# Two embedding gathers of the third token chunk moved from POOL's opening into its stream of products

## The chip, the cores and the metric

The kernel runs on one core of one Trainium2 chip. The metric is the device time of one execution in microseconds (us). A core has five instruction streams, called here as the profile calls them: PE (matrix products), DVE (vector engine), ACT (activations and evacuations), POOL (GpSimd) and SP (which only issues DMAs). Each stream is executed in its own order; streams meet only at semaphores.

## The reference, cut to what matters

Two sequences of 1024 tokens, 256 channels. An embedding row is gathered for each token from a table of 50257 rows, a domain-dependent low-rank correction is added, and then a one-layer block follows: layer norm, a linear recurrence over time in place of attention (16 heads, a state of 16x16 each), an output projection, a second layer norm and a projection with weights and activations rounded to 8-bit steps.

```python
base = emb_table[token_ids]; dom = domain_map[token_ids]
out = base
for d in range(n_domains):
    out = out + 0.1 * corr_d(base) * (dom == d)
...
state = retention * state + Gamma * einsum('bhi,bhj->bhij', v_t, k_t)
y_t = einsum('bhij,bhj->bhi', W_static + state, q_t)
...
h = h + y @ out_w.T + out_b
h = h + quantised_linear(layernorm(h))
```

## The kernel before, in words

The 2048 tokens are cut into four chunks ("items" 0 to 3) of 512 tokens: 128 partitions by four tokens each. A table row with its domain number is 257 words; one gather (L401, an indirect DMA issued by POOL) fetches 128 of them, one per partition, so a chunk takes four gathers. `gathers c.h` in a calendar stands for the two gathers of half `h` of chunk `c`.

The recurrence is cut into 64 units per pair of chunks and runs in groups of four units; there are eight groups per chunk and 32 in all. For group g the work passes through the engines like this:

- SP: `rows_v(g)` brings the v rows, replicated over the partitions, into `vg` (L373).
- POOL: two products `uu <- vg, kk` (L473), one for each half of `kk`. Group g owns the products 2g and 2g+1, counted from 0. They count up `s_u`. Before the first of the two POOL waits for its `vg` rows and for PE to have combined group g-3, because `uu` has three buffers.
- PE: `combine(g)` (L1137) waits for both products of the group, `s_u >= 2(g+1)`, and contracts them into `w_ps`.
- DVE: `scan(g)` (L892), then the products `zz` (L909, L923).
- PE: `collect` (L1157) eleven slots after the combine of the same group.

Beside this, each chunk passes through its own preparation: `base_t` (PE transposes of the gathered rows, L959, which wait for the gathers), `domain` (ACT), `dom`, `expand`, `corr` (PE), layer norm (DVE and ACT), `xhat_t`, then the projections `v`, `k`, `q` (L1005 and L1019).

The order in which these parts stand among the groups is written out by hand in five strings, one per engine (L60 to L111). An entry `24: gathers 2.1` means: in slot 24. A slot is one unit of the recurrence, four slots are one group, and slot -1 is the opening, before the first group. On POOL each even slot first issues its product and then whatever the calendar names for the slot. So what stands at slot 12 comes behind product 6, the first of group 3, and ahead of product 7, the second of group 3.

Who reads the gathers of chunk 2: PE's `base_t 2.0` at slot 31, and ACT's `domain 2` at slot 32. Who reads those of chunk 1: `base_t 1.0` in the opening of PE, ahead of `q 0.1`, and `base_t 1.1` at slot 2.

Of the kernel before, what the change touches and what calls it, by code (L numbers as in the profile page):

```python
# [104 lines left out]
    copy_k 3.0, read_k 3.0; 28: copy_v 3.1, store 1.0; 29: store 1.1; 32: store 2.0, store 2.1, store 3.0, store 3.1  # L105
"""
POOL_CALENDAR = """
    -1: gathers 0.1, gathers 0.0, decays 0.0, gathers 2.0, gathers 1.0, gathers 1.1; 19: after 0.1; 24: gathers 2.1;
    26: gathers 3.0; 30: gathers 3.1; 67: bias 0.0; 74: out 0.0, out 0.1; 99: bias 1.0; 106: out 1.0, out 1.1; 124:
    assist 3.0; 126: assist 3.1, assist 3.2; 127: bias 2.0, out 2.0, out 2.1, bias 3.0, bias 3.1, out 3.0  # L110
"""  # L111
# [1154 lines left out]
```

## Time and profile before

| | us |
|---|---|
| median of three runs | 250.55 (250.49 to 251.88) |
| the profiled execution, its own time | 249.17 |
| its span, first to last instruction | 247.3 |
| mean granted clock of TensorE over the span | 0.982 of full speed |

The profile belongs to one execution. Its time exceeds its span by 1.87 us, which lies ahead of the first and behind the last instruction. Times within it are counted from the start of the span. In a row of a timeline the first number is the start, the second the time from the start of the first instruction to the end of the last; what stands in brackets is the idle time of that engine just before, and what ended it.

### The profile page before, as it was taken

To read this page: it belongs to the slowest core of one execution; us is meant where nothing else is said; L and a number is where in the kernel's file an instruction comes from. 1 tells how busy PE (TensorE), PEld (TensorE's weight loads), DVE (VectorE), ACT (ScalarE), POOL (GpSimd) and SP (SyncE) were. 2 spreads that over 40 slices of the span, in tenths; PEclk is the share of its full clock that TensorE was granted. 3 is DMA by queue.
4 is the path that set the end of the run, shared out by engine and by line. 5 is a ranking of instruction groups with operands and counts; after the bars stand their busy time and mean duration, and the time that the engine had idled before them with its cause. 6 is when DMAs were issued, how large, how long until landed. Compare 5 with 4: busy or idle time off the path is not lost.

```text
span 247.3 us, 7702 instructions
## 1 busy us (share of the span) xinstructions
PE 218.7 (88%) x3202; PEld 159.0 (64%) x3202; DVE 192.3 (78%) x385; ACT 108.0 (44%) x272; POOL 195.1 (79%) x104
## 2 busy tenths in 40 slices
PE   4999986998889999999989999999895996498871
PEld 4889643776557586685856876858563684266760
DVE  1058894598956986898799978897989996988593
ACT  6405665135422221888840218898400237700250
POOL 5970019999999999998599999565999999879232
PEclk9999999999999999999999999999999999889995
DMA  5594127411053931101460260014331700000202
GB/s 155 123 257 152 44 75 209 147 45 42 8 146 90 269 83 53 46 1 45 143 196 9 59 200 3 0 44 124 97 128 54 203 3 4 1 3 3 85 0 85
DMA packets 19442, 21.24 MB, mean 86 GB/s; under 512 B 2416, under 2 KB 13904, under 8 KB 19408
## 3 DMA queue, kind: packets, MB, share of 16 engines
q1 hardware_dynamic: 18640, 18.65, 25.4%
q0 software_dynamic: 768, 2.11, 3.3%
q8 instruction: 25, 0.41, 0.7%
q14 instruction: 9, 0.07, 0.1%
HBM read 14.98 MB, written 5.77 MB: 84 GB/s over the span
## 4 chain that ended last, share of the span: by engine, by line
PE 62%; DVE 12%; issue 9%; ACT 7%; DMA 5%; POOL 4%; DVEq 0%; POOLq 0%; ACTq 0%
PE y_ps L1157 10%; PE scr L1005 10%; PE w_ps L1137 9%; PE scr L1019 5%; PE scr L1034 4%; PE scr L982 4%; PE scr L995 4%; PE scr L959 4%; PE y_ps L1148 2%; PE scr L1072 2%; PE scr L1058 2%; PE scr L1086 2%; POOL uu L473 2%; DMA v_far<-v_sb 2%; DMA vg<-v_far 1%
## 5 line engine op out<-in xcount | busy, mean ns | idle before, releaser
L473 POOL TENSOR_TENSOR uu<-vg,kk 128x1024 f32<-128x1024 f32 x64 | 149.9, 2381 | 29.5 <-DMA vg<-v_far 20.4
L923 DVE TENSOR_TENSOR zz<-e_hg,q_ps 128x1524 f32<-128x1524 f32 x29 | 50.1, 1728 | 0.0
L892 DVE TENSOR_TENSOR_SCAN e_hg<-decay,w_ps 128x512 f32<-128x512 f32 x32 | 39.0, 1218 | 10.3 <-PE w_ps L1137 9.8
L1137 PE MATMUL w_ps<-uu,comb 128*32 128x128 f32 x1024 | 34.9, 275 | 1.5 <-POOL uu L473 1.1
L1137 PEld LDWEIGHTS w_ps<-uu,comb 128*32 128x32 f32 x1024 | 27.2, 110 | 9.2 <-issue 7.3
L1157 PE MATMUL y_ps<-zz,coll 128*32 128x128 f32 x768 | 28.2, 280 | 3.8 <-DVE zz L923 3.0
L1157 PEld LDWEIGHTS y_ps<-zz,coll 128*32 128x32 f32 x768 | 19.9, 111 | 17.8 <-issue 8.7
L553 ACT ACTIVATE junk<-tok_dom 128x256 bf16<-128x256 f32 x24 | 9.7, 407 | 28.4 <-DVE tok_dom L690 28.4
L909 DVE TENSOR_TENSOR zz<-e_hg,q_ps 128x512 f32<-128x512 f32 x32 | 21.7, 679 | 0.0
L401 POOL DMA_INDIRECT tok_dom<-in_table,ids_sb x16 | 15.5, 969 | 6.2 <-issue 3.5
L690 DVE TENSOR_TENSOR tok_dom<-scr,tok_dom 128x512 f32<-128x512 f32 x16 | 11.0, 689 | 8.7 <-PE scr L995 4.4
L1005 PE MATMUL scr<-act_t,wv 128*128 128x512 f32 x32 | 15.8, 616 | 1.9 <-ACT kk L536 1.1
L1019 PEld LDWEIGHTS scr<-act_t,wk 128*32 128x32 f32 x512 | 13.9, 110 | 5.3 <-issue 4.6
L1019 PE MATMUL scr<-act_t,wk 128*32 128x128 f32 x512 | 16.5, 274 | 0.8 <-issue 0.7
L544 ACT ACTIVATE y_t<-y_ps 128x512 f32<-128x512 f32 x8 | 4.7, 590 | 27.4 <-PE y_ps L1157 27.4
L1005 PE MATMUL scr<-act_t,wq 128*128 128x512 f32 x32 | 15.6, 611 | 0.9 <-ACT kk L536 0.9
L1099 PE MATMUL y_ps<-idf 128*128 128x128 f32 x98 | 13.3, 297 | 3.2 <-DMA idf<-in_ident 3.2
L1157 PE MATMUL y_ps<-zz,sely 128*32 128x128 f32 x256 | 13.3, 279 | 2.9 <-DVE zz L909 2.8
L995 PE MATMUL scr<-wproj,mid_t 128*128 128x256 f32 x64 | 15.3, 385 | 0.0
L982 PE MATMUL scr<-emb_t,wexp 128*128 128x256 f32 x64 | 14.7, 383 | 0.3 <-ACT dom_row L646 0.3
L1099 PEld LDWEIGHTS y_ps<-idf 128*128 128x128 f32 x98 | 12.9, 213 | 3.2 <-DMA idf<-in_ident 3.2
L681 DVE SCALAR_TENSOR_TENSOR mid_t<-dom_row,domcol,scr 128x256 f32<-128x256 f32 x16 | 7.0, 476 | 9.7 <-issue 7.6
(126 smaller groups left out, 378.1 us busy)
## 6 DMA issues: line engine op xcount, KB each, us to landing
vg<-v_far SPq DMA_DIRECT2D x32, 256.0 KB, 3.9
v_far<-v_sb SPq DMA_DIRECT2D x8, 256.0 KB, 3.8
out_h<-tok_dom SPq DMA_DIRECT2D x8, 256.0 KB, 2.1
k_far<-kk SPq DMA_DIRECT2D x12, 128.0 KB
k_sb<-k_far SPq DMA_DIRECT2D x4, 384.0 KB, 3.3
wexp<-in_w_exp SPq DMA_DIRECT2D x1, 256.0 KB
tok_dom<-in_table,ids_sb POOLq DMA_INDIRECT x16, 5.2
wproj<-in_w_proj SPq DMA_DIRECT2D x1, 256.0 KB
```

The costliest lines, as they stand in the source:

```text
L401: pool.indirect_dma_start(tok_dom[:, TT * c + t, :], None, table, ix).then_inc(s_base[c][t // 2], 16)
L473: pool.tensor_tensor(uu[:, g % NU, two], v_of.to_broadcast(shape), k_of.to_broadcast(shape), ALU.mult).then_inc(s_u, 1)
L892: dve.tensor_tensor_scan(states(g).rearrange("p a m -> p (a m)"), decay[:, NA * n:NA * (n + 1)].rearrange("p a m -> p (a m)"), w.rearrange ...
L909: dve.tensor_tensor(zz[:, g % NZ, :, BLK - 1], states(g), q3, ALU.mult).then_inc(s_z, 1)
L923: dve.tensor_tensor(z, e.to_broadcast(shape), q.to_broadcast(shape), ALU.mult).then_inc(s_z, 1)
L982: last = pe.matmul(scr_two[bank][:, e, :], wexp[:, k_, P * e:P * e + P], emb_t[:, k_, T // 2 * h:T // 2 * (h + 1)], start=(k_ == 0), stop= ...
L995: last = pe.matmul(scr_two[bank][:, i, :], mid_t[:, k_, P * t:P * t + P], wproj[:, k_, :], start=(k_ == 0), stop=(k_ == KD - 1))
L1005: last = pe.matmul(scr[:, bank, :], weight[:, k_, P * hg:P * hg + P], act_t[:, k_, :], start=(k_ == 0), stop=(k_ == KD - 1))
L1019: last = pe.matmul(scr[32 * o:32 * o + 32, bank, MB * hp:MB * (hp + 1)], wk[:, k_, w_of], act_t[:, k_, MB * o:MB * (o + 1)], start=(k_ == ...
L1099: pe.matmul(bank[:, 0:P], idf[:], idf[:], start=True, stop=True)
L1137: last = pe.matmul(w_ps[32 * hp:32 * hp + 32, g % NW, a], comb[:, NA * n + a, hp], uu[:, g % NU, hp, a], start=True, stop=True, skip_group ...
L1157: last = pe.matmul(y_ps[32 * a:32 * a + 32, MB * o:MB * (o + 1)], w_of, zz[:, g % NZ, a, o], start=False, stop=True, skip_group_check=True)
```

## The change

In POOL's calendar the entry `gathers 2.0` leaves the opening, where it stood ahead of the four gathers of chunk 1, and is put at slot 12. Nothing else is changed.

```diff
 POOL_CALENDAR = """
-    -1: gathers 0.1, gathers 0.0, decays 0.0, gathers 2.0, gathers 1.0, gathers 1.1; 19: after 0.1; 24: gathers 2.1;
+    -1: gathers 0.1, gathers 0.0, decays 0.0, gathers 1.0, gathers 1.1; 12: gathers 2.0; 19: after 0.1; 24: gathers 2.1;
```

POOL's instructions around both places, from the copy of the decay factors in the opening on, before (-) and now (+). L401 is a gather, L473 a product:

```order
 L453 MEMSET decay 128x32
 L455 COPY decay<-ret_pow 128x32x127
-L401 DMA tok_dom<-in_table,ids_sb 128x257 x6
+L401 DMA tok_dom<-in_table,ids_sb 128x257 x4
 L473 ISA
-L473 TENSOR_TENSOR uu<-vg,kk 128x1024 x13
+L473 TENSOR_TENSOR uu<-vg,kk 128x1024 x7
+L401 DMA tok_dom<-in_table,ids_sb 128x257 x2
+L473 TENSOR_TENSOR uu<-vg,kk 128x1024 x6
 L401 DMA tok_dom<-in_table,ids_sb 128x257 x2
 L473 TENSOR_TENSOR uu<-vg,kk 128x1024
```

Two of the six gathers ahead of the first product now stand behind the seventh product, and six products follow them before the next pair of gathers.

PE's instructions from `combine` of group 3 to the first `v` and `k` of chunk 1 stand as they stood, as do those of the other three engines. L1137 is a combine, L1157 a collect, L959 here the transposes `xhat_t` of chunk 1:

```order
36 L1137 MATMUL w_ps<-uu,comb 32x128 x16
37 L1113 MATMUL scr<-ws_diag,ones 128x128 x2
38 L1157 MATMUL y_ps<-zz,coll 32x128 x12
39 L1157 MATMUL y_ps<-zz,sely 32x128 x4
40 L1137 MATMUL w_ps<-uu,comb 32x128 x16
41 L959 MATMUL scr<-idf,tmp_f 128x128 x8
42 L1005 MATMUL scr<-act_t,wv 128x512 x2
43 L1019 MATMUL scr<-act_t,wk 32x128 x32
```

No row of PE moved; the second row L1137 is the combine of group 4, and all that stands below it on PE comes after it.

## Rows read from the trace of the kernel before

**Rows 1.** The page's chain that ended last: shares of the span by engine.

```profile
PE 62%; DVE 12%; issue 9%; ACT 7%; DMA 5%; POOL 4%; DVEq 0%; POOLq 0%; ACTq 0%
```

**Rows 2.** Timeline of POOL: the opening, the products, the next gathers.

```profile
11.35 0.98 POOL L401 DMA_INDIRECT tok_dom<-in_table,ids_sb  x1 [0.17 <-issue]
...
17.64 0.95 POOL L401 DMA_INDIRECT tok_dom<-in_table,ids_sb  x1 [0.31 <-issue]
36.03 30.55 POOL L473 TENSOR_TENSOR uu<-vg,kk 128x1024 f32<-128x1024 f32 x13 [17.44 <-DMA vg<-v_far]
66.71 0.99 POOL L401 DMA_INDIRECT tok_dom<-in_table,ids_sb  x1
68.01 0.95 POOL L401 DMA_INDIRECT tok_dom<-in_table,ids_sb  x1 [0.30 <-issue]
68.97 2.39 POOL L473 TENSOR_TENSOR uu<-vg,kk 128x1024 f32<-128x1024 f32 x1
```

**Rows 3.** Chain that ended last, where PE takes over POOL's first group.

```profile
36.03 5.01 POOL uu L473 x2
...
41.17 1.08 PE w_ps L1137 x32
```

**Rows 4.** Timeline of POOL: products 7, 9, 12, 17 and 19 alone.

```profile
52.56 2.38 POOL L473 TENSOR_TENSOR uu<-vg,kk 128x1024 f32<-128x1024 f32 x1
...
57.21 2.40 POOL L473 TENSOR_TENSOR uu<-vg,kk 128x1024 f32<-128x1024 f32 x1
...
64.19 2.38 POOL L473 TENSOR_TENSOR uu<-vg,kk 128x1024 f32<-128x1024 f32 x1
...
83.22 2.37 POOL L473 TENSOR_TENSOR uu<-vg,kk 128x1024 f32<-128x1024 f32 x1
...
87.90 2.36 POOL L473 TENSOR_TENSOR uu<-vg,kk 128x1024 f32<-128x1024 f32 x1
```

**Rows 5.** Timeline of PE: the combines of groups 3, 4, 8 and 9 and two neighbours.

```profile
57.41 1.08 PE L1137 MATMUL w_ps<-uu,comb 128*32 128x128 f32 x32
...
61.02 0.43 PE L1157 MATMUL y_ps<-zz,sely 128*32 128x128 f32 x8 [1.10 <-DVE zz L909]
61.27 1.06 PE L1137 MATMUL w_ps<-uu,comb 128*32 128x128 f32 x32
...
85.65 1.09 PE L959 MATMUL scr<-idf,tok_dom 128*128 128x128 f32 x8
86.67 1.08 PE L1137 MATMUL w_ps<-uu,comb 128*32 128x128 f32 x32
...
92.40 1.08 PE L1137 MATMUL w_ps<-uu,comb 128*32 128x128 f32 x32
```

**Rows 6.** Chain that ended last, around the transposes of chunks 1 and 2.

```profile
62.32 1.21 PE scr L959 x8
...
85.72 1.02 PE scr L959 x8
```

**Rows 7.** Timeline of POOL, around 115 us.

```profile
114.67 4.71 POOL L473 TENSOR_TENSOR uu<-vg,kk 128x1024 f32<-128x1024 f32 x2 [1.20 <-PE w_ps L1137]
```

**Rows 8.** The gathers' landing times, all 16.

```profile
DMA to landing us min/median/max: 2.9/5.2/5.8
```

**Rows 9.** DMA traffic from 8 to 24 us; then PE's first projection (timeline).

```profile
DMA packets 2753, 3.04 MB, mean 190 GB/s; under 512 B 896, under 2 KB 1888, under 8 KB 2752
...
25.91 1.95 PE L1005 MATMUL scr<-act_t,wv 128*128 128x512 f32 x4
```

**Rows 10.** Timeline of DVE: two like operations at 36 us, two products later.

```profile
35.91 0.42 DVE L828 TENSOR_TENSOR lagw<-lagw,lam_sb 128x256 f32<-128x256 f32 x1
36.37 2.46 DVE L829 TENSOR_TENSOR lagw<-lagw,lam_sb 128x256 f32<-128x256 f32 x1
...
51.63 1.73 DVE L923 TENSOR_TENSOR zz<-e_hg,q_ps 128x1524 f32<-128x1524 f32 x1
...
66.75 1.72 DVE L923 TENSOR_TENSOR zz<-e_hg,q_ps 128x1524 f32<-128x1524 f32 x1
```

## The prediction

> **What bounds the kernel now.** I read the chain that ended last first. PE holds 62% of it and POOL only 4% [rows 1], so POOL matters at a few places only: where PE starts a combine later than it could. The timeline of POOL comes next. In the opening POOL issues its gathers and then sits idle for 17.44 us until the first `vg` rows land; from 36.03 on it runs 13 products without a gap [rows 2]. So the reader is to see two POOLs: one with time to spare, and one that works back to back. The change carries two gathers from the first to the second. Then I set POOL's products beside PE's combines, group by group. The first group shows the handover: its two products end at 36.03 + 5.01 = 41.04 and PE's combine starts at 41.17, 0.13 us later [rows 3]. For a later group, the time from the end of its second product to the start of its combine, less 0.13, is what POOL may lose before PE is late:
>
> - Group 3: product 7 ends at 52.56 + 2.38 = 54.94 [rows 4], combine at 57.41 [rows 5]: 2.34 us to spare.
> - Group 4: product 9 ends at 59.61, combine at 61.27: 1.53 us.
> - Group 8: product 17 ends at 85.59, combine at 86.67: 0.95 us.
> - Group 9: product 19 ends at 90.26, combine at 92.40: 2.01 us.
>
> Of the groups from 3 to 13 the eighth leaves the least. From group 15 on it is the other way round: POOL waits 1.20 us for a combine [rows 7].
>
> **What is taken out of the opening.** Two gathers, from 11.35 on and of 0.98 us each at most [rows 2], leave POOL's opening with their gaps, and the four gathers of chunk 1 behind them are issued some 2.5 us earlier. Nobody gains by it. POOL's own next work waits for `vg`, with 17.44 us of cover [rows 2]. The reader of chunk 1, `base_t 1.0`, stands on PE behind projections that start at 25.91 [rows 9], while a gather lands within 5.8 us of its issue [rows 8]: even before the change the last one of chunk 1, issued at 17.64 [rows 2], is there by 24. So I count the opening at nothing. From below it is bounded by the traffic: the two gathers move 2 x 128 x 257 x 4 bytes = 0.26 MB, which at the 190 GB/s of that stretch [rows 9] are 1.4 us. That would be won only if something on the path waited for a load there. PE's first projection, which needs the weights, started without a wait [rows 9]. I take 0 and keep -1.4 for a rival.
>
> **What is added to the stream of products.** How much a pair of gathers costs there is shown by the next pair, which already stands among products. Product 12 starts at 64.19 [rows 4] and product 13 at 68.97, with two gathers of 0.99 and 0.95 us between them [rows 2]: 4.78 us. Without gathers products follow each other every (64.19 - 36.03) / 12 = 2.35 us. So a pair of gathers pushes the stream back by 2.43 us. I take 2.45; the neighbouring reading, end of product 12 to start of product 13, gives 2.4, and a dearer first gather in a pair could give 2.5. What is queued behind the two gathers: product 7 and all later ones, and through them the combines of groups 3 and up, the scans on DVE behind those, and on SP the later `rows_v`, which are issued long before they are needed and keep their lead since POOL reads them later too.
>
> **What reaches PE.** Product 7 now ends at 57.39, and the combine of group 3 could start at 57.52 instead of 57.41. This tenth is hidden: a little later PE stands idle for 1.10 us before 61.02, waiting for DVE [rows 5]. Product 9 ends at 62.06, so the combine of group 4 starts at 62.19 instead of 61.27: 0.92 us late. A part is won back at once, because the eight transposes behind it were stretched to 1.21 us by a wait for ACT, against 1.02 us for eight such transposes elsewhere [rows 6]; some 0.73 us go on into the `v` projection of chunk 1. From there PE runs on with little idle. Product 17 now ends at 88.04, so the combine of group 8 starts at 88.17 instead of 86.67: 1.50 us late, whatever the lateness on the way was, as long as it was less. Group 9 is then safe: its products are ready at 92.84, while PE reaches it at 92.40 + 1.50 = 93.90. So the delay that PE carries past 90 us is 1.50 us.
>
> Is it given back later? At 114.67 POOL waited for PE [rows 7]; its stream, late by 2.45, now meets a combine late by 1.50, so that wait should shrink from 1.20 to about 0.25, and from there POOL trails PE as before. Further on the chain moves between PE, DVE and ACT, but each of these pieces was started by a PE instruction that is itself late. I see no wait that is fixed in time, so I count nothing back. The gathers themselves arrive in good time: issued before 55.1, landed by 61, and read by `base_t 2.0` at 85.65 [rows 5].
>
> The sum for the profiled execution: 249.17 + 1.50 = 250.7, its span 247.3 + 1.5 = 248.8. That execution was 1.38 us faster than the median of the three runs, so the time I predict is 250.55 + 1.50 = 252.05, say 252.0. The bounds from the rows: 0.73 if the lateness at group 4 is all that stays, and 2.45 if everything POOL loses is carried to the end.
>
> **A rule that speaks against the change.** The rows first: at 36 us two like DVE operations with both inputs in SBUF stand behind each other, and the one that meets POOL's first product takes 2.46 us instead of 0.42 [rows 10]; so DVE and POOL do shut each other out in this kernel. The Trainium skill (SBUF — State Buffer, "Who interferes with whom") says that the two share one pair of ports under an exclusive lock, and that DMAs issued from GpSimd can starve for descriptors while DVE holds it in a two-port mode. By that rule the moved gathers could take longer among DVE's work than in the empty opening. The trace so far does not bear it out for gathers: the one at 66.71 ran beside a DVE product of 1.72 us [rows 10] and took 0.99 us, against 0.98 in the opening [rows 2].
>
> **The rivals.**
>
> 1. *Nothing is lost.* The opening does hide a wait for traffic and gives back up to the 1.4 us above, or a later stretch where DVE sets the pace swallows PE's lateness. For it: four of the five engines are untouched and the lateness is small. Against it: the first projection did not wait [rows 9], and PE is 62% of the chain [rows 1]. Time: 250.55 + 1.50 - 1.4 = 250.6.
> 2. *All of it is carried.* PE's lateness reaches POOL's full 2.45 us, which takes combines that were in truth waiting on POOL more tightly than the starts show. Time: 253.0. Against it: group 9 alone leaves 2.01 us.
> 3. *The gathers are held by DVE.* Each of the two is shut out for the length of one DVE product of 1.73 us, as at 51.63 [rows 10]. POOL is then late by 2.45 + 3.46 = 5.91, less the 0.95 of group 8, so PE by 4.96 us. Time: 255.5. It decides from the point where POOL loses more than 0.95 + 2.5 = 3.45 us, when PE is later than 1%. For it: the 2.46 us of L829. Against it: the gathers at 66.71 and 68.01.
>
> [...]
>
> **How the numbers follow.** Forecast 0.68, first rival 0.15, second 0.10, third 0.07. About 1% (2.5 us) is what a measurement of this kernel can tell from no change. Faster by over 1% needs more than the first rival can give: 0.02. Slower by over 1%: the third rival and a third of the second, 0.10. The rest, 0.88, is within 1%. The range of 250.3 to 253.2 holds the forecast, the first rival to its end and the second; outside are the third and the scatter of single runs.
>
> **What would show it.** In the new profile: gathers at about 52.7 and 53.9, each under 1.05 us, product 7 from 55.0; the first product still at 36.0; a PE wait for POOL before the combine of group 4 of about 0.9 us and a second one before that of group 8 of 0.6 to 0.8; POOL's wait near 116 us down to about 0.25; a span of 248.8. Gathers over 2 us at 53 would speak for the third rival, a combine of group 8 still at 86.7 for the first, one at 89.1 for the second. I am wrong if PE reaches 115 us with less than 0.5 us of delay.

## The result, and the profile after

The changed kernel takes 252.05 us (median of 20 runs, 251.61 to 253.97), the kernel before in the same sitting 251.07 us (20 runs, 248.96 to 252.11). The ratio is 1.0063, with a 95% interval of 1.0041 to 1.0085: 1.58 us slower, between 1.0 and 2.1. (The medians differ by 0.98 us and the means of the runs by 1.50, 252.46 against 250.97.) Here and below a run that took over 1.5% longer than the fastest of the same kernel is left out of the ratio. The profiled execution has a span of 250.1 us (247.3 before) and the same mean granted clock, 0.982.

POOL's timeline of the changed kernel, from the first product on (start, time, instruction, idle time before it):

```profile
35.20 17.69 POOL L473 TENSOR_TENSOR uu<-vg,kk 128x1024 f32<-128x1024 f32 x7 [19.17 <-DMA vg<-v_far]
53.03 0.99 POOL L401 DMA_INDIRECT tok_dom<-in_table,ids_sb  x1
54.33 0.95 POOL L401 DMA_INDIRECT tok_dom<-in_table,ids_sb  x1 [0.30 <-issue]
55.30 14.01 POOL L473 TENSOR_TENSOR uu<-vg,kk 128x1024 f32<-128x1024 f32 x6
69.46 0.99 POOL L401 DMA_INDIRECT tok_dom<-in_table,ids_sb  x1 [0.16 <-issue]
...
74.24 0.99 POOL L401 DMA_INDIRECT tok_dom<-in_table,ids_sb  x1 [0.16 <-DMA vg<-v_far]
...
81.36 0.99 POOL L401 DMA_INDIRECT tok_dom<-in_table,ids_sb  x1 [0.16 <-issue]
...
117.45 4.71 POOL L473 TENSOR_TENSOR uu<-vg,kk 128x1024 f32<-128x1024 f32 x2 [1.30 <-PE w_ps L1137]
```

The moved gathers stand at 53.03 and 54.33 and cost what gathers cost elsewhere [rows 2]. The last line answers to [rows 7]: POOL's wait for PE there has not shrunk, 1.30 against 1.20 us. So in these two profiles PE is as late there as POOL is, 2.8 us (117.45 - 114.67); 0.28 of this lies ahead of the first `v` (26.19 instead of 25.91).

The first product started 0.83 us earlier than before (35.20 against 36.03), because its `vg` rows landed earlier. Nothing came of it: the first two products took 6.10 us instead of 5.01 (chain), across DVE's L829, and ended at 41.31, 0.27 later than before.

PE's timeline of the changed kernel, the lines that answer to [rows 5], with the combines of groups 3, 4 and 8 and the `v` projection of chunk 1:

```profile
57.73 1.08 PE L1137 MATMUL w_ps<-uu,comb 128*32 128x128 f32 x32
...
61.29 0.43 PE L1157 MATMUL y_ps<-zz,sely 128*32 128x128 f32 x8 [1.04 <-DVE zz L909]
62.36 1.08 PE L1137 MATMUL w_ps<-uu,comb 128*32 128x128 f32 x32 [0.64 <-POOL uu L473]
...
65.25 1.95 PE L1005 MATMUL scr<-act_t,wv 128*128 128x512 f32 x4 [0.79 <-ACT act_t L504]
...
89.46 1.08 PE L1137 MATMUL w_ps<-uu,comb 128*32 128x128 f32 x32
```

The new wait of 0.64 us for POOL at group 4 is there. The combine of group 8 starts at 89.46, with no wait for POOL ahead of it: product 17 had ended at 85.91 + 2.38 = 88.29. Something other than POOL made PE late between 65.25 and 89.46. That stretch, in windows of PE from the start of `v` of chunk 1 to the start of the combine of group 8 (length, PE busy with its records, granted clock, DMA share, GB/s), for the kernel before and for the changed one:

```profile
64.25:86.67 22.42, 21.31 (x382) 1.00 0.51 142
```

```profile
65.25:89.46 24.21, 22.34 (x383) 1.00 0.47 133
```

The same work at the same granted clock of 1.00 takes 1.79 us longer, while the DMA engines are busy for a smaller share. The chain of the changed kernel shows where (start, us, what):

```profile
69.96 0.64 PE w_ps L1137 x19
70.60 0.17 issue
70.76 0.45 PE w_ps L1137 x5
71.21 0.40 issue
71.61 0.44 PE w_ps L1137 x6
72.05 0.33 issue
72.38 0.39 PE w_ps L1137 x2
...
82.77 0.42 PE w_ps L1137 x12
83.20 0.27 issue
83.47 0.43 PE w_ps L1137 x4
83.90 0.32 issue
84.22 0.72 PE w_ps L1137 x15
```

A combine of 32 products, undisturbed 0.87 us in this view, takes 72.77 - 69.96 = 2.81 us. PE waits for no semaphore that the profile shows ("issue"), and between the gaps its products come slowly too. In each such place the first gap comes 1 to 2 us after POOL has begun a pair of gathers (69.46, 74.24, 81.36). In the kernel before the pairs are issued from 66.71, 71.52 and 78.64, and its chain reads beside the second of them:

```profile
71.52 1.91 PE scr L1005 x4
...
74.44 1.75 PE scr L1019 x64
76.19 0.87 PE w_ps L1137 x32
```

Nothing is stretched there. Summed by pair, as the excess over the same products undisturbed (0.87 for a combine, 1.75 to 1.89 for a `k` projection): before +1.67 (first `k`), 0, +0.85 (combine), together 2.5; after +1.94 (combine), +1.09 (`k` and the combine behind it, 3.71 instead of 2.62), +1.29 (combine), together 4.3. The difference, 1.8, is what the stretch grew by.

Stages of every profile, worked out from PE's timelines (us; the second column of numbers also shows what POOL's waits at groups 3 and 4 cost):

| | first `v` starts at | to combine of g4 | to `v` of chunk 1 | to combine of g8 | to the end of the span |
|---|---|---|---|---|---|
| before | 25.91 | 35.36 | 2.98 | 22.42 | 160.6 |
| before_again | 27.34 | 35.37 | 2.98 | 22.59 | 160.8 |
| changed | 26.19 | 36.17 | 2.89 | 24.21 | 160.6 |
| after_again | 26.30 | 36.18 | 2.88 | 24.11 | 161.9 |
| e1_swap | 28.03 | 36.19 | 2.99 | 21.50 | 160.7 |
| e7_repeat | 25.72 | 36.34 | 2.89 | 24.08 | 161.9 |
| e2_two_at_12 | 25.82 | 38.91 | 2.89 | 21.60 | 162.4 |
| e4_all_open | 33.58 | 34.17 | 2.99 | 20.37 | 162.0 |
| e3_slot20 | 26.01 | 35.34 | 4.35 | 23.43 | 160.6 |
| e8_late3 | 28.75 | 35.35 | 2.99 | 22.06 | 160.65 |
| e9_move_late3 | 25.97 | 36.23 | 2.88 | 22.31 | 160.6 |
| e10_gate | 26.30 | 35.35 | 2.98 | 22.39 | 162.4 |
| e11_gate_all | 26.14 | 35.22 | 2.99 | 20.36 | 160.6 |
| e12_four_at_24 | 25.94 | 36.20 | 2.89 | 24.11 | 161.9 |

### The profile page after: what moved, and what is told of

Same layout as the page of the kernel before. It is cut to its first block, busy times and chain, and to the rows that moved or that the text cites. A ratio compares the mean times of both kernels' runs of the same rounds, so it can differ in the third digit from the quotient of the medians.

```text
span 250.1 us, 7702 instructions
## 1 busy us (share of the span) xinstructions
PE 220.6 (88%) x3202; PEld 160.5 (64%) x3202; DVE 192.5 (77%) x385; ACT 107.8 (43%) x272; POOL 196.2 (78%) x104
## 4 chain that ended last, share of the span: by engine, by line
PE 70%; DVE 8%; POOL 7%; issue 6%; ACT 5%; DMA 3%; SPq 0%; POOLq 0%; DVEq 0%; ACTq 0%
PE w_ps L1137 10%; PE y_ps L1157 10%; PE scr L1005 10%; PE scr L982 6%; PE y_ps L1099 6%; PE scr L995 5%; POOL uu L473 5%; PE scr L1034 5%; PE scr L1019 5%; PE scr L959 3%; PE y_ps L1148 2%; PE scr L1072 2%; PE scr L1058 2%; PE scr L1086 2%; DMA vg<-v_far 1%
## 5 line engine op out<-in xcount | busy, mean ns | idle before, releaser
L473 POOL TENSOR_TENSOR uu<-vg,kk 128x1024 f32<-128x1024 f32 x64 | 150.9, 2392 | 31.1 <-DMA vg<-v_far 19.2
L923 DVE TENSOR_TENSOR zz<-e_hg,q_ps 128x1524 f32<-128x1524 f32 x29 | 50.1, 1727 | 0.0
L1137 PE MATMUL w_ps<-uu,comb 128*32 128x128 f32 x1024 | 36.2, 275 | 3.3 <-POOL uu L473 1.8
L1137 PEld LDWEIGHTS w_ps<-uu,comb 128*32 128x32 f32 x1024 | 27.5, 110 | 12.3 <-issue 8.5
L1157 PE MATMUL y_ps<-zz,coll 128*32 128x128 f32 x768 | 28.1, 280 | 3.7 <-DVE zz L923 3.0
L1157 PEld LDWEIGHTS y_ps<-zz,coll 128*32 128x32 f32 x768 | 19.9, 111 | 17.8 <-issue 8.7
L909 DVE TENSOR_TENSOR zz<-e_hg,q_ps 128x512 f32<-128x512 f32 x32 | 21.7, 678 | 0.0
L401 POOL DMA_INDIRECT tok_dom<-in_table,ids_sb x16 | 15.5, 972 | 6.0 <-issue 3.5
L1099 PE MATMUL y_ps<-idf 128*128 128x128 f32 x98 | 14.5, 314 | 3.2 <-DMA idf<-in_ident 3.2
L1099 PEld LDWEIGHTS y_ps<-idf 128*128 128x128 f32 x98 | 14.0, 229 | 3.3 <-DMA idf<-in_ident 3.2
L1157 PE MATMUL y_ps<-zz,sely 128*32 128x128 f32 x256 | 13.0, 275 | 2.9 <-DVE zz L909 2.8
```

Of the source, the lines that this page charges most:

```text
L401: pool.indirect_dma_start(tok_dom[:, TT * c + t, :], None, table, ix).then_inc(s_base[c][t // 2], 16)
L473: pool.tensor_tensor(uu[:, g % NU, two], v_of.to_broadcast(shape), k_of.to_broadcast(shape), ALU.mult).then_inc(s_u, 1)
L909: dve.tensor_tensor(zz[:, g % NZ, :, BLK - 1], states(g), q3, ALU.mult).then_inc(s_z, 1)
L923: dve.tensor_tensor(z, e.to_broadcast(shape), q.to_broadcast(shape), ALU.mult).then_inc(s_z, 1)
L1099: pe.matmul(bank[:, 0:P], idf[:], idf[:], start=True, stop=True)
L1137: last = pe.matmul(w_ps[32 * hp:32 * hp + 32, g % NW, a], comb[:, NA * n + a, hp], uu[:, g % NU, hp, a], start=True, stop=True, skip_group ...
```

## The experiments

Theories after the result. **1a**: PE's wait for POOL at group 4 is carried. **1b**: POOL holds the combine of group 8, as predicted. **2**: PE loses time in gaps beside the gathers issued between `v` of chunk 1 and the combine of group 8. **3**: the last gathers of the opening delay DVE's first statistics, in some executions.

**e1_swap.** Six gathers stay in the opening, those of chunk 2 last.

```diff
-... decays 0.0, gathers 2.0, gathers 1.0, gathers 1.1; 19: ...
+... decays 0.0, gathers 1.0, gathers 1.1, gathers 2.0; 19: ...
```

> The gathers of chunk 2 stay in the opening but stand behind those of chunk 1, so this is the half of the change that frees the first place in the opening. POOL's stream of products is as before. If the change costs time only through POOL's products (theory 1), the ratio to before is 1.000, within 0.3%, the first product starts at 35.2 to 36.0 us and the stretch from v of chunk 1 to the combine of group 8 lasts as before (22.4 us, with its short PE gaps varying by a microsecond). If chunk 1's earlier gathers are worth something (rival), the ratio is 0.995 or less.

Ratio 1.0006 (0.9973 to 1.0039): the order within the opening is worth nothing that can be measured; what costs is that two gathers leave it for the products. Its first `v` came late, at 28.03. The products and gathers behind the opening stand in the same order as in the kernel before, but POOL's first later pair follows PE's `v` of chunk 1 by 1.60 us (68.81 - 67.21) instead of 2.46 (66.71 - 64.25), and the stretch takes 21.50 instead of 22.42.

**e7_repeat.** The kernel before, with one more product into an idle tile at slot 12: POOL's time without a moved gather. (ACT's first use of that tile waits for it.)

```diff
+if slot == 12:
+    pool.tensor_tensor(tmp_b..., v_of, k_of, ALU.mult).then_inc(s_spare, 1)
```

> All gathers stand as before; in slot 12, where the change put the two gathers, POOL repeats product 6 into an idle tile (extra work, result not used). This costs POOL's stream about 2.33 us and no gather traffic. Theory 1 (POOL's lateness alone): as with the change, PE waits about 0.6 us for POOL before the combine of group 4 and is 0.65 us late at the v of chunk 1, 1.4 us at the combine of group 8; ratio 1.0055, between 1.003 and 1.008. Theory 2 (it is the moved gathers' own traffic or descriptor work that slows PE): ratio 1.000 to 1.002.

Ratio 1.0070 (1.0036 to 1.0105). POOL's timeline, then PE's (line numbers are a few higher than in the kernel before; L477 is the added product, L1143 the combine):

```profile
52.66 2.37 POOL L477 TENSOR_TENSOR tmp_b<-vg,kk 128x1024 f32<-128x1024 f32 x1
```

```profile
62.06 1.08 PE L1143 MATMUL w_ps<-uu,comb 128*32 128x128 f32 x32 [0.53 <-POOL uu L474]
```

A product that moves no data by DMA reproduces the loss, the wait at group 4 and the long stretch behind it (24.08). So the moved gathers need do nothing to PE themselves. What suffices is that POOL's stream is pushed back by some 2.4 us, and with it the three later pairs against PE's work.

**e2_two_at_12.** Both pairs of chunk 2 at slot 12.

```diff
+... gathers 1.0, gathers 1.1; 12: gathers 2.0, gathers 2.1; 19: after 0.1; 26: ...
```

> Twice the suspected cost at the same place: the second pair of chunk 2, which stood at slot 24, is put at slot 12 as well. POOL loses 4.9 us ahead of product 7, but by the combine of group 8 no more than with the change. If the wait at group 4 is what counts (theory 1a): product 9 ends 4.9 us later, combine of group 4 late by 3.4 us, 3.2 us of it carried on: ratio 1.012 to 1.014. If only the lateness at group 8 counts, or the change costs through something else than POOL's place (theory 1b, 2): ratio 1.006, as with the change.

Ratio 1.0093 (1.0050 to 1.0136). PE's timeline at groups 3 and 4:

```profile
60.09 1.08 PE L1137 MATMUL w_ps<-uu,comb 128*32 128x128 f32 x32 [2.70 <-POOL uu L473]
...
64.73 1.08 PE L1137 MATMUL w_ps<-uu,comb 128*32 128x128 f32 x32 [1.91 <-POOL uu L473]
```

Up to group 4 the loss is about the expected one (38.91, +3.55 against 3.4). But with one pair fewer in the stretch behind it that takes 21.60, 2.6 less than in the changed kernel. The ratio lies below the expected 1.012 to 1.014, though its interval reaches into them.

**e4_all_open.** All twelve later gathers in the opening.

```diff
+... gathers 2.0, gathers 1.0, gathers 1.1, gathers 2.1, gathers 3.0, gathers 3.1; 19: after 0.1;
```

> The other direction: all twelve gathers of chunks 1 to 3 stand in the opening, none among the products. POOL then issues its last gather at about 26 us, still ahead of the first product, and its stream of products runs without a stop, 2.4, 4.9 and 7.3 us earlier from products 13, 14 and 16 on. Theory 1: before, PE was not held by POOL anywhere, so nothing is won: ratio 1.000, within 0.3%. Theory 2 (gather traffic between 66 and 85 us makes PE's short gaps marked issue): those gaps, 1.1 us in the trace of before and over 2 us in that of the change, are gone, and the ratio is 0.993 to 0.996.

Ratio 1.0187 (1.0132 to 1.0242); expected was no change or a gain. In the stretch the gain came: without gathers it takes 20.37. The opening paid for it; PE's timeline there:

```profile
25.54 0.27 PE L959 MATMUL scr<-idf,tmp_f 128*128 128x128 f32 x1 [1.83 <-issue]
...
28.35 0.37 PE L959 MATMUL scr<-idf,tmp_f 128*128 128x128 f32 x1 [1.04 <-issue]
```

PE's transposes come singly, over 1 us apart, and the first `v` starts at 33.58, 7.7 us late. A part of this is the clock: behind these gaps the granted clock is 0.50 from 26 to 32 us, the lower of its two levels (1.2 GHz), where the openings of the kernel before and of the changed one have 1.00 throughout.

**e3_slot20.** The moved pair at slot 20, where POOL has passed group 4.

```diff
+... gathers 1.0, gathers 1.1; 19: after 0.1; 20: gathers 2.0; 24: gathers 2.1; ...
```

> The change, but the two gathers stand at slot 20, behind product 10, instead of slot 12. The combine of group 4 then can't wait for them; POOL's stream is late by 2.45 us from product 11 on, as with the change. Theory 1a (only the wait at group 4 counts): the loss is gone, ratio 1.000 to 1.002. Theory 1b (as predicted, POOL holds the combine of group 8): ratio 1.006, with a PE wait for POOL there. Theory 2 (PE's short gaps between the v of chunk 1 and the combine of group 8 grow when the later gathers run 1.5 us later against PE): that stretch lasts about 24 us, as with the change, against 21.5 to 22.4 with the stream of before; no wait for POOL at group 4 or 8; ratio 1.003 to 1.006.

Ratio 1.0086 (1.0057 to 1.0116), more than theory 2 gave (up to 1.006). The wait at group 4 is gone (35.34), but the gathers at 62.14 and 63.43 fall beside the next step, the transposes and their evacuation by ACT. PE's `v` of chunk 1, four large products, then PE's window over them:

```profile
65.70 3.28 PE L1005 MATMUL scr<-act_t,wv 128*128 128x512 f32 x4 [2.10 <-ACT act_t L504]
```

```profile
65.70:68.98 3.28, 3.27 (x8) 0.57 0.03 6
```

It begins 1.4 us later after the combine than before (4.35 against 2.98): ACT waits 1.35 us for the transposes before it starts at 64.25 (62.95 before). And it takes 3.28 us instead of 1.95, but not because of a gather beside it: the granted clock is 0.57 there, between its levels of 2.4 and 1.2 GHz, after PE had stood idle for 2.10 us, and 3.28 x 0.57 = 1.87 us at full clock. So the loss in this profile is in part the clock's, and the 1.0086 is no measure of the three later pairs.

**e8_late3.** The kernel before, with chunk 3's gathers at slots 44 and 48.

```diff
-26: gathers 3.0; 30: gathers 3.1;
+44: gathers 3.0; 48: gathers 3.1;
```

> The kernel before, with the four gathers of chunk 3 taken from slots 26 and 30 to slots 44 and 48, where PE has long matmuls and POOL has 7 us to spare. Theory 2: the stretch from v of chunk 1 to the combine of group 8 loses the gaps that stood beside these gathers and lasts 20.4 to 21.5 us instead of 22.4, ratio 0.993 to 0.997. If gather traffic has nothing to do with PE's gaps: 22 us as before, ratio 1.000.

Ratio 0.9987 (0.9948 to 1.0026): no gain to be measured, where 0.993 to 0.997 was expected. The stretch fell only to 22.06 (20.4 to 21.5 expected), and this profile's first `v` came at 28.75. DVE's timelines show where that start wanders, though not why: the first operation with a correction's result, in the kernel before, the changed one and e8_late3:

```profile
17.09 0.69 DVE L690 TENSOR_TENSOR tok_dom<-scr,tok_dom 128x512 f32<-128x512 f32 x1 [1.08 <-PE scr L995]
```

```profile
17.37 0.69 DVE L690 TENSOR_TENSOR tok_dom<-scr,tok_dom 128x512 f32<-128x512 f32 x1 [0.86 <-PE scr L995]
```

```profile
19.92 0.69 DVE L690 TENSOR_TENSOR tok_dom<-scr,tok_dom 128x512 f32<-128x512 f32 x1 [3.43 <-remote]
```

**before_again, after_again.** Both kernels once more, for a second profile.

> The kernel before once more, for a second profile of it: how much PE's short gaps differ from one execution to the next. If they hang on the order of the instructions (theory 2), the stretch from v of chunk 1 to the combine of group 8 lasts 21.5 to 22.8 us, as in the two profiles so far with this stream. If they are chance, anything from 20.4 to 24.2 us.

> The changed kernel once more, for a second profile. Theory 2: the stretch from v of chunk 1 to the combine of group 8 lasts 23.5 to 24.5 us again, and PE waits for POOL about 0.6 us before the combine of group 4. If the gaps are chance: anything from 20.4 us on, and where it is under 23 us, PE waits for POOL at the combine of group 8, as was predicted.

The stretch repeats within 0.2 us (22.59; 24.11), the wait at group 4 as well. The first `v` does not: 25.91 and 27.34 before. Over the five profiles with six gathers ahead of the first `v` (both of before, e1, e8, e7) its mean is 27.15, from 25.72 to 28.75; over the eight with four (both of the changed kernel, e2, e3, e9, e12, and the next two, e10 and e11) it is 26.08, and none is above 26.30.

**e10_gate.** Six gathers ahead of the products, the last pair held until ACT has evacuated the first `v`.

```diff
+... gathers 1.0, gathers 1.1, gate 0.0, gathers 2.0; 19: ...
+def gate(c, h):
+    taken(pool, "v", c, h)
```

> The gathers of chunk 2 stay ahead of the first product, behind those of chunk 1, but POOL holds them back until ACT has evacuated the first v projection (28 to 29 us), so the opening up to there has four gathers beside it, as with the change, and the stream of products is that of before. Theory 3 (the last gathers in the opening delay DVE's first statistics and so the first projection in some executions; the change wins about 1.1 us there): the first v projection starts at 25.7 to 26.4 us, DVE's idle time before its first statistics is 0.8 to 1.1 us, and the ratio is 0.994 to 0.998. If the openings of 27.3 to 28.8 us in three of five profiles with six early gathers were chance: ratio 1.000. A rival cost: the gathers now run beside the first v copies and delay the first product past 36.5 us; then 1.000 or more.

Ratio 0.9994 (0.9965 to 1.0023). The profile has the early start (26.30) and the short stretch (22.39), the time shows no gain: theory 3 is not confirmed by the time. (Of this profile, at a mean granted clock of 0.969, the part behind group 8 took 162.4 instead of 160.6 us, which hides the gain in it. Six of the 12 runs have a mean clock of 0.970 or less, against 3 of the 23 of the kernel before in that sitting; the other six average 249.96 us, the other 20 of before 250.61. That leans to theory 3 and does not show it.)

**e9_move_late3.** The changed kernel with chunk 3's gathers at 44 and 48.

```diff
-24: gathers 2.1; 26: gathers 3.0; 30: gathers 3.1;
+24: gathers 2.1; 44: gathers 3.0; 48: gathers 3.1;
```

> The change, and besides the gathers of chunk 3 at slots 44 and 48. The wait for POOL at the combine of group 4 stays (0.6 us, 0.73 carried on); by the combine of group 8 POOL is 2.4 us ahead of the stream of before. Theory 2: the stretch from v of chunk 1 to the combine of group 8 lasts 22.0 to 23.0 us instead of 24.2; ratio 1.000 to 1.003. If the long stretch comes from something other than the gathers that stand in it: 24 us, ratio 1.006.

Ratio 0.9994 (0.9966 to 1.0023). The wait at group 4 stays (0.62 us), the stretch falls from 24.2 to 22.31, and with it no loss is left to be measured. Of theories 1a and 2, the second is worth more.

**e11_gate_all.** No gather among the products up to group 8: those of chunk 2 behind the gate, those of chunk 3 at 44 and 48.

```diff
+... gathers 1.0, gathers 1.1, gate 0.0, gathers 2.0, gathers 2.1; 19: after 0.1;
+44: gathers 3.0; 48: gathers 3.1; ...
```

> As the last, with both pairs of chunk 2 held back to there and the gathers of chunk 3 at slots 44 and 48, so that no gather stands in POOL's stream between the v of chunk 1 and the combine of group 8. Theories 2 and 3 together: that stretch lasts about 20.4 us, as with all gathers in the opening, and the first v starts at 25.7 to 26.4 us: ratio 0.988 to 0.993, less what eight gathers beside the first copies of v and k cost there (up to 2 us, ratio up to 0.998).

Ratio 0.9866 (0.9830 to 0.9902), median 247.2 us: faster than both kernels, and by a little more than expected (0.988 to 0.998). POOL's opening, then the window of PE over the stretch and the `q` projection in it:

```profile
29.09 1.51 POOL L401 DMA_INDIRECT tok_dom<-in_table,ids_sb  x1 [13.06 <-ACT v_sb L528]
...
33.41 1.22 POOL L401 DMA_INDIRECT tok_dom<-in_table,ids_sb  x1 [0.30 <-issue]
```

```profile
64.35:84.71 20.36, 19.93 (x382) 1.00 0.41 123
```

```profile
80.15 1.96 PE L1009 MATMUL scr<-act_t,wq 128*128 128x512 f32 x4 [0.43 <-DVE r_ps L859]
```

The four held gathers stand in what was 17.44 us of idle time [rows 2], no later than the first `vg` rows allow (first product at 35.42), and the stretch has no "issue" gap.

This gives the length without gathers, 20.36 (20.37 in e4_all_open), and with it the price of the pairs: +1.70 for the one beside the first `k` (e8_late3), +1.95 for the one beside a combine (e9_move_late3), +2.06 for the three of the kernel before and +3.85 for the three of the changed one. The sums by pair above, 2.5 and 4.3, exceed the last two by nearly half a microsecond: without the third pair PE waits 0.43 us for DVE before `q`, so that much of its price is no loss.

**e12_four_at_24.** The changed kernel with the second pair moved directly behind the first, so that it falls beside `v`.

```diff
-24: gathers 2.1; 26: gathers 3.0;
+24: gathers 2.1, gathers 3.0;
```

> The changed kernel, with the first pair of gathers of chunk 3 at slot 24, directly behind the pair that stands there, instead of at slot 26. In the two profiles of the changed kernel three pairs of gathers stand between PE's v of chunk 1 and the combine of group 8, issued from 69.46, 74.24 and 81.36 us; PE's 32 or 64 small products that fall 1 to 3 us behind each start take 2.82 instead of 0.87, 2.73 instead of 1.75 and 2.16 instead of 0.87 us. In the kernel before the second pair falls beside the v projection, four large products, and costs nothing (1.91 us as always). Theory 2a: a pair costs time only where PE issues many small products just then. Moved, the second pair (72.0 to 74.2) again falls beside the v projection (72.8 to 74.7), so the k projection takes 1.75 again; PE is then 1 us earlier, so the third pair falls beside the q projection and costs at most half of its 1.29. The combine of group 8 would be ready at 87.2 to 87.9, but its product on POOL ends at 88.3: the stretch from v of chunk 1 to that combine comes to 23.1 to 23.3 (24.2 in the changed kernel), with POOL's wait at group 8 that the prediction had foreseen. Ratio to the kernel before 1.001 to 1.004 (1.006 for the changed kernel). Theory 2b: each pair costs the same wherever it falls: stretch 24.2, ratio 1.006. Theory 2c: four gathers in a row load the DMA engines more than two pairs: stretch above 24.5, ratio above 1.007.

Ratio 1.0096 (1.0054 to 1.0139), the stretch 24.11: theory 2a's 23.1 to 23.3 and 1.001 to 1.004 missed, and the total of 2b (24.2) met. Its chain:

```profile
72.39 1.92 PE scr L1005 x4
74.30 0.35 PE y_ps L1157 x8
74.66 0.26 issue
74.92 0.89 PE y_ps L1157 x24
75.81 1.75 PE scr L1019 x64
...
81.79 0.64 PE w_ps L1137 x18
...
84.14 0.47 PE w_ps L1137 x8
84.61 1.92 PE scr L1005 x4
```

The pair from 71.79 on left `v` and `k` alone, as expected, and cost 0.50 us in the collect between them. But PE, now earlier, put its next combine wholly beside the third pair (from 81.18): 84.61 - 81.79 = 2.82 us, +1.95 instead of +1.29. So 2b's reason, the same cost everywhere, does not hold: what a pair costs depends on what of PE's work it falls beside, but I could not say beforehand how much. That the large products of `v` are spared holds here and in the kernel before; e3_slot20 does not speak against it, since its long `v` ran at a clock of 0.57.

## Why the prediction was right or wrong, point by point

- **The time** came out right, 252.05 against 252.0, and the sign too. That it agrees to 0.05 is luck: the kernel before had a median of 251.07 in this sitting, not the 250.55 of the sum. Two of the terms did not come out.
- **Cost of the pair among products**: right, gathers of 0.99 and 0.95 us, product 7 at 55.30 against the predicted 55.0. (The first product was not "still at 36.0" but at 35.20; its pair took longer by more than that, as shown above.)
- **Combine of group 3** hidden by the wait for DVE: right. That wait is still 1.04 us.
- **Combine of group 4**: right. To it the stage grew by 0.81, of which 0.10 was won back at once: 0.71 against the predicted 0.73. PE's wait there was 0.64 us, not about 0.9.
- **"PE runs on with little idle" and "POOL holds the combine of group 8, 1.50 us late"**: this is the step that failed. POOL had 1.04 us to spare there (88.29 + 0.13 against 89.46). PE itself was late by more than POOL: +1.65 us in the stretch (24.16 against 22.5, means of two profiles each), because the three later pairs, pushed back by 2.4 us or more, now fall beside a combine, a `k` projection and a combine, where before the middle one fell beside `v` and cost nothing. The rows that carried the prediction measure waits for semaphores, and this loss has none. e9_move_late3 shows it by taking two of the pairs away (22.31), e11_gate_all by taking all three (20.36). Why gathers hold PE up stays open.
- **POOL's wait near 116 us** was to shrink to 0.25: wrong for the same reason. It is 1.30, since PE is as late as POOL.
- **The opening at nothing**: mis-sized, it seems. The first `v` starts 1.07 us earlier on the mean of the profiles (27.15 against 26.08). That is near the bound of -1.4 that I kept for a rival. It is the least certain term, since the starts with six gathers scatter by 3 us over five profiles, and e10_gate had the early start and no gain in time.
- **The sum**: +0.71 + 1.65 - 1.07 = 1.3 us against 1.58 (1.0 to 2.1) measured. The agreement of 1.50 with it rests on two errors that cancel, 0.9 too little for the stretch (0.77 of its 1.65 predicted) and 1.07 too much for the opening. One more term may be in it: 11 of the 20 runs of the changed kernel have a mean granted clock of 0.970 or less, against 15 of the 84 of the kernel before in the later sittings. At the highest mean clocks (0.981 and 0.982) the changed kernel averages 251.74 us (6 runs) and the kernel before 250.92 (18 runs of those sittings), 0.8 apart. So up to half of the 1.58 may lie in the greater number of runs with a lower clock; whether the change brings that about, no run here shows.
- **The rule on ports**: it was not put to the test. The moved gathers took 0.99 and 0.95 us among DVE's work, as in the opening, so the third rival fell. But what DVE ran beside them (L923, L853, L855, L860, L862, L909) has one input in PSUM each (`q_ps`, `scr`, `r_ps`), and so has the product of 1.73 us from which the rival took its price, while both inputs of the L829 that stood for it lie in SBUF. The last gather of e11_gate_all, at 33.41, ran beside such an operation (`coll<-sely,ret_pow`, 32.54 to 38.40) and took 1.22 us. The first (nothing lost) had its gain in the opening, without the rest; the second (all 2.45 us carried) came nearer to what PE carries in these two profiles, 2.8 us at 117 us, but by another mechanism.

## What to carry to other kernels

A transfer that is placed in an engine's busy stream costs that engine's time, and also shifts every later transfer against the others' work; set the starts of those beside what the other engines do 1 to 3 us later, before and after. Waits for semaphores do not show it: compare the length of whole stretches of the same work, and look for "issue" pieces. Here idle time ahead of the first product was the place for such gathers, but behind the opening's own critical steps (e11_gate_all), not among them (e4_all_open). And look at the granted clock of a stretch before its length is put down to a neighbour (e3_slot20).

## What of the hardware was not expected

A pair of gathers issued by POOL (2.2 us) can hold PE up by as much as 1.95 us, though PE waits for no semaphore of theirs. It is not the load of the DMA engines as such. Two windows of PE in the changed kernel, the held `k` with the combine behind it and, from `q` on, a piece that takes as long as before (4.53 against 4.52 us):

```profile
75.70:79.40 3.70, 3.31 (x97) 1.00 0.28 76
84.93:89.46 4.53, 4.53 (x48) 1.00 0.82 283
```

The share of the DMA engines is 0.28 where PE is held and 0.82 where it is not. The cause stays open. One candidate is the fetching of instructions, which the page of the changed kernel lists as a queue of 25 packets with 0.41 MB, 16 KB each. The Trainium skill (Runtime: NRT & Kernel Launch, "Instruction fetch mechanics") says that each engine's sequencer fetches its program by DMA in blocks of 16 KiB, and that this is hidden by the rate of issue. The size agrees with the trace. But the packets of that queue do not stand where PE is held: the DMA traffic of the changed kernel beside the third held combine, from 82.77 to 84.93 us, has the two other queues alone,

```profile
q1 hardware_dynamic: 312, 0.33, 50.4%
q0 software_dynamic: 24, 0.08, 38.5%
```

as it has in the kernel before around its gaps (67.8 to 69.8 and 80.4 to 82.2), while three packets fall into the stretch of e11_gate_all, where nothing is held. So at these places PE did not wait for such a packet.

The same kernel's tail differs between executions. PE's windows from 190 to 200 us, in the first and the second profile of the changed kernel:

```profile
190.00:200.00 10.00, 7.86 (x128) 1.00 0.48 156
```

```profile
190.00:200.00 10.00, 8.06 (x124) 0.83 0.49 151
```

At a granted clock of 0.83 instead of 1.00, a mix of the levels of 2.4 and 1.2 GHz, the part behind group 8 took 161.9 instead of 160.6 us. The two profiles are of one kernel, and their 1.3 us are nearly as large as the effect studied. PE had been idle for 1.82 us in both just before its clock parted.
